# Row maxima folded into the counts by GpSimd, softmax terms and values as half-precision pairs

## The edit

For groups 1 to 7 the score takes two products for a head instead of three. The gathered maxima are turned by an F32 transpose, copied to SBUF by ScalarE, written to DRAM, and read back by SyncE's queue spread over all 128 partitions into a ring of four tiles (`stage`, one pair each); GpSimd replaces each by the counts minus the maximum, and VectorE adds that tile to the scaled scores in place. Group 0 keeps the product with the selector. ScalarE takes the exponential twice, once into a half-precision tile (`ph`) and once in place; GpSimd subtracts the two for the low half. `ph` holds four pairs, so the second four of a group wait for `attend` of the first four. `attend` sums with two half-precision products for a head instead of one F32 product, and multiplies with the values (split into a pair too) by three. The counts are taken 16 times as large, which cancels when the terms are divided by their sum.

```diff
@@ -65,10 +67,11 @@
         sc_hl = sb("sc_hl", [P, 2, HEADS, P], F16)
         oht = sb("oht", [P, SEQ], F16)
         lnc = sb("lnc", [P, SEQ], F32)
-        val = sb("val", [P, DM], F32)
-        mT = sb("mT", [P, 2, GT], F16)
-        selm = sb("selm", [P, HEADS, P], F16)
-        prob = sb("prob", [P, 2, PAIRS, GT], F32)
+        mT = sb("mT", [P, GT], F16)
+        mcol = sb("mcol", [HEADS, GT], F32)
+        stage = sb("stage", [P, STAGES, 2, GT], F32)
+        ph = sb("ph", [P, 2, PAIRS, GT], F16)
+        val_hl = sb("val_hl", [P, 2, DM], F16)
...
+                sp.dma_start(tok_max[a], mcol[:, :]).then_inc(s_mw, 16)
+                sp.wait_ge(s_mw, 16 * a)
+
+            def spread_max(i, a):
+
+                sp.wait_ge(s_pl, a * PAIRS + i + 1 - STAGES)
+                sp.dma_start(stage[:, i % STAGES], tok_max[a, 2 * i:2 * i + 2].partition_broadcast(P)).then_inc(
+                    s_mp[i % STAGES], 16)
+
+            write_max(1)
+            for i in range(4):
+                spread_max(i, 1)
             for g in range(GROUPS - 1):
-                for j in range(TILES):
-                    sp.wait_ge(s_fin, g * TILES + j + 1)
-                    store(j, g, fin[:, j])
+                a = g + 1
+                for i in range(4, PAIRS):
+                    spread_max(i, a)
+                if g > 0:
+                    for j in range(TILES):
+                        sp.wait_ge(s_fin, (g - 1) * TILES + j + 1)
+                        store(j, g - 1, fin[:, j])
+                if a + 1 < GROUPS:
+                    write_max(a + 1)
+                    for i in range(4):
+                        spread_max(i, a + 1)
+            for j in range(TILES):
+                sp.wait_ge(s_fin, (GROUPS - 2) * TILES + j + 1)
+                store(j, GROUPS - 2, fin[:, j])
             for j in range(TILES):
                 sp.wait_ge(s_last, j + 1)
                 store(j, GROUPS - 1, h1[:, j])
...
+
+            def count_minus_max(i, a):
+                n = (a - 1) * PAIRS + i
+                pool.wait_ge(s_mp[i % STAGES], 16 * (n // STAGES + 1))
+                nc.gpsimd.tensor_tensor(stage[:, i % STAGES], lnc[:, a * GT:(a + 1) * GT].unsqueeze(1).broadcast_to(
+                    [P, 2, GT]), stage[:, i % STAGES], ALU.subtract).then_inc(s_xm, 1)
+
+            def low_weights(i, a):
+
+                pool.wait_ge(s_exp, a * PAIRS + i + 1)
+                pr = slice(2 * (i % 4), 2 * (i % 4) + 2)
+                nc.gpsimd.tensor_tensor(ph[:, 1, pr, :], stage[:, i % STAGES], ph[:, 0, pr, :],
+                                        ALU.subtract).then_inc(s_pl, 1)
 
             def row_norm(j, a):
...
@@ -390,7 +440,11 @@
             pool.wait_ge(s_idi, 1)
             pool.wait_ge(s_tokw, 16)
             gather_rows(0)
-            for p in range(EARLY):
+            for i in range(PAIRS):
+                if i in (1, 3, 5):
+                    piece_low(i // 2)
+                low_weights(i, 0)
+            for p in range(3, EARLY):
                 piece_low(p)
             pool.wait_ge(ld["gam"], 32)
             for j in range(TILES):
@@ -398,11 +452,29 @@
             for j in range(TILES):
                 row_plus_beta(j, 0)
             gather_rows(1)
+            pool.wait_ge(s_lnc, 4)
+            for n in range(4):
+                count_minus_max(n, 1)
             pool.wait_ge(s_idm, 2)
             gather_max(2)
             for g in range(GROUPS):
                 a = g + 1
                 for i in range(UNITS):
+                    if a < GROUPS and i == 0:
+                        low_weights(0, a)
+                        low_weights(1, a)
+                        count_minus_max(4, a)
+                    if a < GROUPS and i == 1:
+                        low_weights(2, a)
+                        count_minus_max(5, a)
+                        low_weights(3, a)
+                        count_minus_max(6, a)
+                        count_minus_max(7, a)
+                    if a < GROUPS and i == 3:
+                        for n in (4, 5, 6):
+                            low_weights(n, a)
+                    if a < GROUPS and i == 4:
+                        low_weights(7, a)
                     if g == 0:
                         for p in unit_pieces(i):
                             piece_low(p)
@@ -418,6 +490,9 @@
                             gather_max(a + 2)
                     if i == 5:
                         low_y(1, a)
+                        if a + 1 < GROUPS:
+                            for n in range(4):
+                                count_minus_max(n, a + 1)
                     if i == 6:
                         for j in range(TILES):
                             row_norm(j, a)
...
@@ -518,12 +594,18 @@
 
             def max_columns(a, ps=psX):
                 act.wait_ge(s_mt, a + 1)
-                need(act, s_sc, (a - 1) * PAIRS)
-                copy(mT[:, a % 2, :], ps[:, 0:GT]).then_inc(s_mtc, 1)
+                if a == 0:
+                    copy(mT[:, :], ps[:, 0:GT]).then_inc(s_mtc, 1)
+                else:
+                    need(act, s_mw, 16 * (a - 1))
+                    copy(mcol[:, :], ps[0:HEADS, 0:GT]).then_inc(s_mtc, 1)
 
             def exps(i, a):
+
                 act.wait_ge(s_add, a * PAIRS + i + 1)
-                pr = prob[:, i // 4, 2 * (i % 4):2 * (i % 4) + 2, :]
+                need(act, s_att, a * 2 + i // 4)
+                pr = stage[:, i % STAGES]
+                nc.scalar.activation(ph[:, 0, 2 * (i % 4):2 * (i % 4) + 2, :], pr, ACT.Exp)
                 nc.scalar.activation(pr, pr, ACT.Exp).then_inc(s_exp, 1)
 
             def inverse_sums(q, a, ps=psZ):
@@ -594,8 +676,8 @@
                 a = g + 1
                 more = a < GROUPS
                 for i in range(UNITS):
-                    if more and i < 5:
-                        exps((0, 2, 4, 5, 7)[i], a)
+                    if more and i < 5 and i != 2:
+                        exps((0, 2, None, 5, 7)[i], a)
                     if more and i == 3:
                         high_y(0, a)
                     if more and i == 5:
@@ -616,6 +698,7 @@
                         exps((1, 3)[i], a)
                     if more and i == 2:
                         inverse_sums(0, a)
+                        exps(4, a)
                     if more and i == 3:
                         if a + 1 < GROUPS:
...
-                    link(nc.vector.tensor_scalar(mhl[:, slot, 0:HEADS], mrow[:, slot, :], scl[:, SC:SC + 1], None,
-                                                 ALU.mult))
-                    nc.vector.scalar_tensor_tensor(mhl[:, slot, HEADS:MROWS], mrow[:, slot, :], scl[:, SC:SC + 1],
-                                                   mhl[:, slot, 0:HEADS], ALU.mult, ALU.subtract).then_inc(s_ms, 1)
+                    dve.wait_ge(s_mg[j], 16)
+                    link(nc.vector.tensor_scalar(mhl[:, j, 0:HEADS], mrow[:, j, :], scl[:, SC:SC + 1], None, ALU.mult))
+                    nc.vector.scalar_tensor_tensor(mhl[:, j, HEADS:MROWS], mrow[:, j, :], scl[:, SC:SC + 1],
+                                                   mhl[:, j, 0:HEADS], ALU.mult, ALU.subtract).then_inc(s_ms, 1)
 
             def add_counts(i, a, ps=psS):
-                q = i // 4
                 dve.wait_ge(s_sc, a * PAIRS + i + 1)
-                need(dve, s_att, (a - 1) * 2 + q + 1)
+                if a == 0:
+                    need(dve, s_pl, i + 1 - STAGES)
+                    rest = lnc[:, 0:GT].unsqueeze(1).broadcast_to([P, 2, GT])
+                else:
+                    dve.wait_ge(s_xm, (a - 1) * PAIRS + i + 1)
+                    rest = stage[:, i % STAGES]
                 nc.vector.scalar_tensor_tensor(
-                    prob[:, q, 2 * (i % 4):2 * (i % 4) + 2, :], ps[:, :].rearrange("p (h t) -> p h t", h=2),
-                    inv[:, SC:SC + 1], lnc[:, a * GT:(a + 1) * GT].unsqueeze(1).broadcast_to([P, 2, GT]), ALU.mult,
+                    stage[:, i % STAGES], ps[:, :].rearrange("p (h t) -> p h t", h=2), inv[:, SC:SC + 1], rest, ALU.mult,
                     ALU.add).then_inc(s_add, 1)
 
             def normalise(q, a, pa=psA, pz=psZ):
@@ -893,17 +976,18 @@
                 nc.vector.tensor_scalar(tmpw[:, p % 2], raw, scl[:, col:col + 1], None, ALU.mult).then_inc(s_tmpd, 1)
 
             dve.wait_ge(s_mz, 1)
-            split_max(0)
+            split_first_max()
             for i in range(PAIRS):
                 add_counts(i, 0, alone_bank[i % 4])
                 if i == 2:
                     dve.wait_ge(s_sum, 3)
                     scales(VL, GA + 1, psZ[:, 0:2])
-                    nc.vector.tensor_scalar(val[:, :], val[:, :], scl[:, VL:VL + 1], None, ALU.mult).then_inc(s_val, 1)
+                    link(nc.vector.tensor_scalar(val_hl[:, 0], val, scl[:, VL:VL + 1], None, ALU.mult))
+                    nc.vector.scalar_tensor_tensor(val_hl[:, 1], val, scl[:, VL:VL + 1], val_hl[:, 0], ALU.mult,
```

(102 more changed lines are left out.)

## What the kernel has to compute

```python
# 2048 tokens, 128 possible ids, width 512, 16 heads of 32
h = rms_norm(rms_norm(emb_table[ids]) @ proj.T)
# causal attention on layernorm(h)
scores = q @ k.T / sqrt(32) + causal
probs = softmax(scores)
h = h + (probs @ v) @ Wo + bo
# feed-forward on x = layernorm(h)
scale = top_k(x @ gate_w, 2).sum()
y = square(relu(x @ up_w)) @ down_w + (x @ expert_weight) * scale
h = h + layernorm(y) * gamma + beta
```

## The kernel as it stood

| | |
|---|---|
| time, median of 3 | 600.88 us (600.77 to 601.03) |
| profiled execution, own time | 600.83 us |
| its span | 598.7 us |
| TensorE busy | 560.3 us (94%) |
| VectorE busy | 294.5 us (49%) |
| ScalarE busy | 254.2 us (42%) |
| GpSimd busy | 178.8 us (30%) |
| last chain: TensorE | 82% of the span |
| TensorE busy, each stretch of 60 us from 200 to 560 us | 60.00 us |
| TensorE busy, 80 to 120 us / 120 to 160 us | 31.51 / 37.52 us |

### One profiled run, no edit

One profiled execution on the slowest core, in us unless ns is written; L12 is line 12 of the kernel. 1 busy time (PEld: TensorE's weight loads), 2 busy tenths in 40 slices (PEclk: granted clock), 3 DMA queues, 4 the chain that ended last, 5 costly groups with the idle time before them and its releaser, 6 DMA issues.

```text
span 598.7 us, 10196 instructions
## 1 busy us (share of the span) xinstructions
PE 560.3 (94%) x4236; PEld 362.5 (61%) x4236; DVE 294.5 (49%) x622; ACT 254.2 (42%) x402; POOL 178.8 (30%) x165
## 2 busy tenths in 40 slices
PE   7877578798999999999999999999999999999994
PEld 5634446554676567665766576666665676567662
DVE  6865578645554346424543455334542553344214
ACT  3556634654354324532354235423642354323321
POOL 4315355576334031502241133213300322022101
PEclk9978897979999999999999999999999999999998
DMA  8958001000011001100100010001000100000000
GB/s 282 406 188 322 1 2 38 1 1 1 1 37 38 1 1 35 38 2 1 36 37 2 1 36 36 2 1 36 19 19 1 36 2 36 1 1 1 36 1 35
DMA packets 11984, 26.50 MB, mean 44 GB/s; under 512 B 2082, under 2 KB 2338, under 8 KB 11299
## 3 DMA queue, kind: packets, MB, share of 16 engines
q1 hardware_dynamic: 9570, 20.48, 9.4%
q0 software_dynamic: 1792, 4.33, 2.6%
q10 hardware_dynamic: 576, 1.05, 0.5%
HBM read 20.35 MB, written 5.51 MB: 43 GB/s over the span
## 4 chain that ended last, share of the span: by engine, by line
PE 82%; DVE 9%; ACT 4%; issue 2%; POOL 2%; DVEq 0%; POOLq 0%; ACTq 0%
PE bank L1167 26%; PE bank L1182 26%; PE bank L1201 6%; PE bank L1138 6%; PE bank L1107 4%; PE bank L1123 2%; PE bank L1129 2%; PE bank L1108 2%; PE bank L1009 1%; PE bank L996 1%; DVE tmpw L893 1%; POOL up_raw L346 1%; PE bank L1073 1%; DVE lnc L703 1%; PE bank L1013 1%
## 5 line engine op out<-in xcount | busy, mean ns | idle before, releaser
L1167 PE MATMUL bank<-xt,up_raw 128*128 128x256 f16 x1536 | 180.3, 275 | 0.0
L1182 PE MATMUL bank<-dn_raw,sq_hl 128*128 128x512 f16 x768 | 178.4, 383 | 0.1
L1167 PEld LDWEIGHTS bank<-xt,up_raw 128*128 128x128 f16 x1536 | 150.7, 99 | 24.2 <-issue 2.9
L1182 PEld LDWEIGHTS bank<-dn_raw,sq_hl 128*128 128x128 f16 x768 | 75.0, 98 | 86.9 <-issue 5.7
L858 DVE TENSOR_TENSOR sq_hl<-sqr,sq_hl 128x512 f16<-128x512 f32 x64 | 45.8, 716 | 125.8 <-ACT sq_hl L444 125.8
L554 ACT ACTIVATE relu<-bank 128x512 f32<-128x512 f32 x64 | 38.2, 597 | 145.2 <-PE bank L1167 145.1
L792 DVE SCALAR_TENSOR_TENSOR prob<-bank,inv,lnc 128x512 f32<-128x512 f32 x64 | 47.4, 748 | 62.4 <-PE bank L1108 62.4
L527 ACT ACTIVATE prob<-prob 128x512 f32<-128x512 f32 x64 | 39.9, 628 | 83.5 <-DVE prob L792 83.4
L351 POOL TENSOR_TENSOR yt_hl<-yn,yt_hl 128x512 f16<-128x512 f32 x14 | 16.6, 1187 | 130.3 <-ACT yt_hl L444 130.3
L1107 PE MATMUL bank<-oht,sc_hl 128*128 128x256 f16 x256 | 46.2, 277 | 1.9 <-DVE prob L792 1.3
L1138 PE MATMUL bank<-wo_raw,yt_hl 128*128 128x512 f16 x192 | 44.0, 379 | 1.5 <-POOL yt_hl L351 1.5
(11 more groups left out here) (211 smaller groups left out, 621.7 us busy)
## 6 DMA issues: line engine op xcount, KB each, us to landing
up_raw<-in_up SPq DMA_DIRECT2D x4, 1024.0 KB, 16.0
dn_raw<-in_down SPq DMA_DIRECT2D x2, 2048.0 KB, 14.8
out_rows<-fin SPq DMA_DIRECT2D x14, 256.0 KB, 2.0
ex_raw<-in_proj_t ACTq DMA_DIRECT2D x4, 256.0 KB, 5.2
dn_raw<-in_wq SPq DMA_DIRECT2D x1, 1024.0 KB, 8.7
dn_raw<-in_wk SPq DMA_DIRECT2D x1, 1024.0 KB, 12.8
prob<-in_wv SPq DMA_DIRECT2D x1, 1024.0 KB, 14.4
wo_raw<-in_wo SPq DMA_DIRECT2D x1, 1024.0 KB, 19.2
```

The costliest lines, as they stand in the source:

```text
L1167: last = mm(psU[n % 2][:, half_ * GT:(half_ + 1) * GT], up_hl[:, k, c // 4, h, w], xt[:, g % 2, b, k, :], start=k == 0 and h == b, stop=k ...
L1182: last = mm(psY[j][:, :], sq_hl[:, n % RING, h, t], dn_hl[:, 2 * i + half_, b], start=i == 0 and half_ == 0 and h == b, stop=i == UNITS - ...
```

## Timing with the edit

New time over old: 1.086, so slower.

The changed kernel took 652.46 us (median of 4 runs, 651.08 to 654.52) against 600.95 us (median of 4): 1.086 times the time before, interval 1.083 to 1.089. It is slower, where 587 us was forecast. In the profiled execution the span grew from 598.7 to 650.5 us, 51.8 us.

What follows compares the result with a forecast made beforehand. TensorE's stream of products was taken to bound the kernel from 160 us to 560 us. 12 + 9 + 4 - 0.5 - 6 - 5 gave about 13 us less: 587 us, range 578 to 597.

Steps and rivals of the forecast that it cites:

- Two products for a head instead of three save 0.22 us a pair: TensorE's scores: four products take two thirds of six's 0.66 us, 0.22 us less; 56 pairs in 7 groups give 12 us.
- `attend` in half precision saves 0.55 us: TensorE's `attend`: half-precision products side by side take about 1.3 us, not 1.87; 0.55 us less, 16 times, 9 us.
- From group 1 on, GpSimd's extra 19 us fit and few waits are to be expected: Groups from 1 on: GpSimd's extra 19 us fit into a group's 56 us; few waits expected.
- the slack of about 6 us between the last score and `attend`: From group 1: a down product, a pair's scores and an up product, about 6 us, cover the longer chain.
- 5 us of stalls: Group 0: GpSimd, still making weights' low halves, gets 16 more tile operations, about 19 us; 5 us of stalls.
- 4 us gained as VectorE no longer splits the maxima: Group 0: VectorE's split goes, and most of the 4.2 us wait for it; 4 us in the sum.
- The start: 6 us more: Before first `attend`: each pair has 0.63 us more ScalarE, then 1.19 us GpSimd; together about 6 us on a bare chain.
- The way to a slower kernel: Narrow half-precision products do not overlap: `attend` takes 4.6 us, 2.8 us more 16 times, near 622 us; slower 0.10.

## Review

### Why the prediction was wrong

The main cause: in groups 1 to 6 the products alone need 59.8 us a group instead of 62.8, but GpSimd's queue was in an order that made ScalarE wait. Two small operations (0.9 us) make `nbias`, the offset of the output norm, which ScalarE needs in the second of a group's eight units. They stood behind the new operations: a subtraction for a low half of the softmax terms, and subtractions of the maxima from the counts, the last of which waits for a transfer. ScalarE waited 41.6 us for `nbias` in six groups, the relu of the next unit came 5 us late in the group that was read, and TensorE then stood still for 3.8 to 4.8 us a group and ran at the lower clock behind that. With only those two operations moved up in GpSimd's queue the kernel took 615.7 us instead of 652.5: 36.7 us, of a slowdown of 51.5. The other two losses lie in the start and in group 0; they are the same operations where little runs beside them, and with the first cause removed they keep the kernel 2.5% slower than before.

Point by point:

- *Two products for a head instead of three save 0.22 us a pair; `attend` in half precision saves 0.55 us.* Right. The scores of a pair went from 0.66 to 0.44 us and an `attend` from 1.87 to 1.20 us. With the stalls removed a group took 59.8 us with TensorE busy throughout, 3.0 us less than before; the forecast terms make 2.8 (the 0.22 us eight times and the 0.55 us twice).
- *From group 1 on, GpSimd's extra 19 us fit and few waits are to be expected.* This is the step that failed. The load was sized rightly (16.4 us busy in a group of the kernel before, 36 after), though not the group, which was put at 56 us and takes 62.8, or 59.8 with the stalls removed. The place that was looked at, the slack of about 6 us between the last score and `attend`, was not the place that stalled. What was not asked is who else waits for GpSimd, and what stands ahead of that in its queue. A changed group of 65.4 us is 59.8 us of products, 3.8 idle and 1.8 of slower products; one of 66.9 us has 3.9 idle and 3.2 slower (TensorE busy 61.62 and 62.99 us for the work that took 59.80 with the two operations moved). Six groups lost 38 us (397.1 against 359.1) where next to none was forecast.
- *The maxima spread by a transfer.* With a ring of eight tiles, so that no transfer waits for a low half of its group, five of the six groups took 61.8 us and one 63.5, and ScalarE's wait for `nbias` was 28.1 us in all instead of 41.6. Moving the two operations alone gave 59.6 to 60.1 with the transfers as they were. So the transfer lengthened the queue, and the order made it count.
- *Group 0: 5 us of stalls, against 4 us gained as VectorE no longer splits the maxima.* Mis-sized: it took 94.7 us instead of 75.0, although the 4.2 us wait for the split is gone. GpSimd also makes the low halves of the weights there, and they stood in the same queue behind the same transfers; TensorE waited 8.8 and 7.0 us for two kinds of weights. With those put ahead, and the two operations moved, group 0 took 85.5 us. In the 10.5 us that are left over the 75.0 of before TensorE still waited 6.5 us for a weight and 11.2 us for count additions; whether for GpSimd's load or for its order stays open.
- *The start: 6 us more, for four pairs' second exponential and low half ahead of `attend`.* Mis-sized: 11.7 us. (The 6 us were not worked out; one after another four pairs would make 7.3.) It was counted for one `attend`, and there are two, in a row. The first came 15.1 us after the first score instead of 8.2, 6.9 more, which is near the forecast; the second came 11.4 us behind the first instead of 5.5, 6.0 more. The second four exponentials write the tiles that the first sums and values still read, so their added work is bare too. Without the second exponential and the low half in group 0 the first gate product came 9.8 us earlier, counted from the first score. A part of the first 6.9 us is not the added chain itself: GpSimd's operations slowed six small VectorE operations from 1.2 to 7.6 us in all, and VectorE's addition for the fourth pair stands behind these. How large that part is was not measured by itself.
- *The way to a slower kernel.* Named were narrow products that do not overlap, 2.8 us more for each `attend`, at 622 us. By the forecast's own terms that comes to about 641 us (600.9 - 12 + 45 - 4 + 0.5 + 6 + 5). They overlap. A kernel slower by queue order was not among the named ways.

### What to carry to other kernels

When work is given to an engine with much idle time, its busy share says nothing about the small operations that already stand in its queue: list for each who waits for it, and put them ahead of whatever waits for a transfer or for another engine. A stall passes from one in-order queue to the next: in the group that was read, 6.8 us of ScalarE's waiting became 3.9 us of an idle TensorE and another 3.2 us of slower products. Where a stage runs alone with nothing beside it, count each added step once for every time that the chain passes it. Two gains that mend the same wait, here the order and the deeper ring, are not to be added.

### What the runs showed of the hardware

Six VectorE operations on 128x2 elements, 0.15 to 0.17 us each with GpSimd idle, took up to 2.05 us each while GpSimd ran operations on 128x512 and 128x1024 F32 tiles, 7.6 us in all instead of 1.2. The first two that were slowed end at 58.26 and 60.34 us, 0.03 and 0.02 us behind the GpSimd operations beside them. The Trainium skill, in SBUF — State Buffer, section "Who interferes with whom", says that VectorE in a two-port mode and GpSimd share a port pair that one of them holds for its whole instruction, while the other blocks. The trace agrees with the blocking, even for two elements a partition; which mode VectorE was in it does not tell. In the run that held GpSimd back until VectorE had scaled the values they were fast again, but the kernel's time moved by less than the runs can tell, as GpSimd's own work then began 2.3 us later.

At the same place of a group TensorE was kept waiting for different times. With the ring of eight tiles it was 1.77 or 1.78 us in five groups, and the granted clock was 1.00 over each of these. In the sixth it was 1.99 us, and from 529 to 531 us the granted clock was 0.50: that group took 63.5 us instead of 61.8. In the changed kernel waits of 3.8 to 4.8 us were each followed by 1.8 to 3.2 us of slower products.
